# Reordering five places of the instruction queues in a decoder block: norm, similarity, mixture and output products

## The chip, the cores and the metric

The kernel runs on one core of one Trainium2 chip. The metric is the device time of that core in microseconds, as the median of several runs; a profile of one execution stands beside it. A core has five queues of instructions that run beside each other: TensorE (PE, with its weight loads as PEld), VectorE (DVE), ScalarE (ACT), GpSimd (POOL) and SyncE (SP), which issues the transfers. They meet only at semaphores.

## The reference

Six blocks are added one after another onto `x` (4 batches of 256 rows, 256 columns), each on a layer norm of `x`. The three that matter here:

```
x = x + attn0(layernorm(x))          # 16 heads of 128; ends in  out @ o_w.T + o_b
x = x + xattn0(layernorm(x), ctx)    # sim = (h @ kv.T @ kv) * scale; layer norm of sim,
                                     # times gamma, plus beta; softmax; added to x
x = x + ffn0(layernorm(x)):
    h     = relu(x @ W1 + b1)
    alpha = softmax(h @ W2 + b2)              # 8 weights for each row
    vx    = einsum('krd,bsd->bskr', V, x)     # "ranks": 8 experts of rank 64
    uvx   = einsum('kdr,bskr->bskd', U, vx)
    out   = einsum('bsk,bskd->bsd', alpha, uvx)
```

After them come a second self-attention, a latent cross-attention and a mixture of experts, which the change doesn't touch.

## The kernel before

Each engine has one list of instructions, written out by hand in the order in which it runs. The helpers named below each issue a few instructions and the waits ahead of them; an engine whose next instruction waits does nothing behind it. There is no planner: what changes is the order of calls in these lists.

**The end of the first attention** (TensorE, from line 2209). After the loop over the heads, the last head (15) is still to be turned, scored and weighed, and the output projection is put between its steps. `out_heads(t, first, last)` (L2066) adds the products of heads `first` to `last` for the row tile `t` into `bank[t % 2]`; each is two matmul records in the trace. `turn_queries` (L1973) transposes queries and keys, `scores` (L1988) makes the score blocks, VectorE masks them (`mask_scores`, L962), `values` (L2003) weighs the values, and VectorE multiplies in the gate (`gate_out`, L978). VectorE then rotates the context keys (L1068 to L1073) and adds the first output tiles to `X` (`add_out`, L1154). TensorE's `out_tile(2, 0)` uses the bank of tile 0 again, so it waits for the first `add_out`.

**The second and third block, in turns over the batches** (TensorE from line 2227, VectorE from 1162, ScalarE from 1646). For a batch `b`: `ln_stats`, `ln_power` (POOL, L691) and `ln_apply` (L898 to L904) make the norm, `ln_turn` (L1904) transposes it, and ScalarE copies it to `HT` (`ln_columns`, L1485). `context_product`, `context_similarity` (L2058), `similarity(b)` (VectorE, L1083 to L1105), `context_exp(b)` (ScalarE, L1602) and `attend_context(b)` (VectorE, L1111 and L1113) are the cross-attention. In the feed-forward, `ffn_hidden` (L2084), `ffn_ranks` (L2094) and `ffn_logits` (L2103) use the transposed norm. `mixture(b)` is the softmax over 8 logits: VectorE subtracts the maximum (L1126 to L1128), ScalarE's `mixture_exp(b)` (L1622) takes the exponential, and VectorE divides (L1130 to L1133). `ffn_alpha` (L2110) transposes the weights, ScalarE copies them (`mixture_columns`, L1627), `ffn_spread` (L2120) spreads them over the ranks, `weigh(b)` (VectorE, L1141) multiplies, `ffn_out` (L2131) makes the output and `add_mixture(b)` (L1147) adds it to `X`. The calls are numbered by batch and by half, as in `ffn_ranks(2, 0)`.

Two waits matter: the ranks of the next batch use the banks that `weigh` reads,

```
def ffn_ranks(b, n):
    if b:
        pe.wait_ge(fa_ok, 2 * b - 1 + n)      # fa_ok: increased by each half of weigh
```

and a layer norm's transposition waits for its `ln_apply`.

**Fused weights.** `fuse(i)` (L2140, L2148, L2159) on TensorE makes weight products for later blocks, between the turns, into two banks; `keep_fused(i)` (L1634 to L1638) on ScalarE copies them out, and `fuse(i)` waits for the copy `i - 2`.

Of the kernel before, what the change touches and what calls it, by code (L numbers as in the profile page):

```python
# [20 lines left out]
H0, D0, CHUNK = 16, 128, 64  # L21
# [71 lines left out]
def ln_before(s, b):  # L93

    return B + WOVEN.index((s, b)) if s in (1, 2, 3) else B * s + b
# [118 lines left out]
def decoder(nc, a, out):  # L214
    with ExitStack() as kept:
# [7 lines left out]
        def sem(name):  # L223
            return kept.enter_context(nc.semaphore(name))
# [283 lines left out]
        outT_ok = sem("outT_ok")  # L508
# [365 lines left out]
        def _(v):  # L874
            link = Chain(v, dve)

            def ln_stats(s, b, place=None):


                at = TB * b if place is None else place  # L880
                two = slice(at, at + TB)
                for i in range(TB):
                    ins = nc.vector.bn_stats(ln_stat[:, at + i, :], X[:, ds(TB * b + i, 1), :].rearrange("p o c -> p (o c)"))
                link(ins)
                if place is not None:
                    nc.vector.memset(ln_none[:, :], 0.0)
                for i in range(TB):
                    ins = nc.vector.bn_aggr(ln_mv[:, at + i, :], ln_stat[:, at + i, :])
                link(ins)
                nc.vector.tensor_scalar(ln_var[:, two], ln_mv[:, two, 1], LN_EPS, None, ALU.add).then_inc(ln_ve, 1)  # L890

            def ln_apply(s, b, place=None):

                at = TB * b if place is None else place
                two = slice(at, at + TB)
                v.wait_ge(ln_pw, ln_before(s, b) + 1)

                link(nc.vector.scalar_tensor_tensor(out=ln_t[:, two], in0=ln_r[:, two], scalar=-0.5, in1=ln_r[:, two],  # L898
                                                    op0=ALU.mult, op1=ALU.mult))
                link(nc.vector.tensor_tensor(ln_t[:, two], ln_t[:, two], ln_var[:, two], ALU.mult))  # L900
                link(nc.vector.scalar_tensor_tensor(out=ln_rstd[:, two], in0=ln_t[:, two], scalar=1.5, in1=ln_r[:, two],
                                                    op0=ALU.add, op1=ALU.mult))
                for i in range(TB):
                    ins = nc.vector.tensor_scalar(HN[:, at + i:at + i + 1, :], X[:, ds(TB * b + i, 1), :],  # L904
                                                  ln_mv[:, at + i, 0:1], ln_rstd[:, at + i:at + i + 1],
                                                  ALU.subtract, ALU.mult)
                ins.then_inc(ln_h, 1)

            def ln_rows(s, b, place=None):

                ln_stats(s, b, place)
                ln_apply(s, b, place)
# [163 lines left out]
            def similarity(b):  # L1076

                n = b % 2
                v.wait_ge(xs_mm, b + 1)
                if b >= 2:  # L1080
                    v.wait_ge(xs_exp, b - 1)
                for t in range(TB):
                    ins = nc.vector.bn_stats(x_stat[:, t, :], XS[:, t, :])  # L1083
                link(ins)
                for t in range(TB):
                    ins = nc.vector.bn_aggr(x_mv[:, t, :], x_stat[:, t, :])
                link(ins)
                nc.vector.tensor_scalar(x_v[:, 0, :], x_mv[:, :, 1], X0_EPS, None, ALU.add).then_inc(xs_ve, 1)
                for t in range(TB):
                    ins = nc.vector.scalar_tensor_tensor(out=x_sim[:, n, t, :], in0=XS[:, t, :],  # L1090
                                                         scalar=x_mv[:, t, 0:1], in1=gam_row[:, :],
                                                         op0=ALU.subtract, op1=ALU.mult)
                ins.then_inc(xs_free, 1)
                v.wait_ge(xs_pw, b + 1)
                link(nc.vector.scalar_tensor_tensor(out=x_v[:, 2, :], in0=x_v[:, 1, :], scalar=-0.5, in1=x_v[:, 1, :],
                                                    op0=ALU.mult, op1=ALU.mult))
                link(nc.vector.tensor_tensor(x_v[:, 2, :], x_v[:, 2, :], x_v[:, 0, :], ALU.mult))
                link(nc.vector.scalar_tensor_tensor(out=x_v[:, 3, :], in0=x_v[:, 2, :], scalar=1.5, in1=x_v[:, 1, :],
                                                    op0=ALU.add, op1=ALU.mult))
                for t in range(TB):  # L1100
                    ins = nc.vector.scalar_tensor_tensor(out=x_sim[:, n, t, :], in0=x_sim[:, n, t, :],
                                                         scalar=x_v[:, 3, t:t + 1], in1=bet_row[:, :],
                                                         op0=ALU.mult, op1=ALU.add)
                link(ins)
                nc.vector.tensor_reduce(x_nm[:, n, :], x_sim[:, n], AX_X, ALU.max, negate=True).then_inc(xs_nm, 1)  # L1105
# [30 lines left out]
            def weigh(b):  # L1136

                for n in range(2):
                    v.wait_ge(fa_mm, 2 * b + n + 1)
                    v.wait_ge(fx_ok, 2 * b + n + 1)  # L1140
                    nc.vector.tensor_tensor(f_ax[:, 2 * n:2 * n + 2, :], f_vx[:, 2 * n:2 * n + 2, :], FA[n],  # L1141
                                            ALU.mult).then_inc(fa_ok, 1)

            def add_mixture(b):

                v.wait_ge(fo_mm, b + 1)
                nc.vector.tensor_tensor(X[:, TB * b:TB * b + TB, :], X[:, TB * b:TB * b + TB, :], FO, ALU.add).then_inc(fo_read, 1)  # L1147
                v.wait_ge(fo_read, b + 1)
# [44 lines left out]
            mixture(1)  # L1193
            add_mixture(0)
            ln_rows(3, 0)
            similarity(3)
            weigh(1)
            attend_context(3)
            ln_rows(2, 3)
            mixture(2)  # L1200
# [4 lines left out]
            mixture(3)  # L1205
            add_mixture(2)
            ln_stats(3, 2)
            weigh(3)
            ln_apply(3, 2)
            add_mixture(3)  # L1210
            ln_rows(3, 3)

# [268 lines left out]
        def _(act):  # L1481
            def ln_columns(s, b, src):

                act.wait_ge(ln_tr, ln_before(s, b) + 1)
                nc.scalar.copy(HT[:, :, ds(S * b, S)], src[:, :].rearrange("p (k t) -> p k t", k=KT)).then_inc(ln_ht, 1)  # L1485
# [128 lines left out]
            def ranks(b, n):  # L1614

                act.wait_ge(fx_mm, 2 * b + n + 1)
                nc.scalar.copy(f_vx[:, 2 * n:2 * n + 2, :], FX[n]).then_inc(fx_ok, 1)

            def mixture_exp(b):

                act.wait_ge(fl_ex, b + 1)
                nc.scalar.activation(f_al[:, 1], f_al[:, 0], ACT.Exp).then_inc(fl_e, 1)  # L1622
# [6 lines left out]
            def keep_fused(i):  # L1629

                act.wait_ge(wp_mm, i + 1)
                m = WEIGHTS[:i].count(WEIGHTS[i])
                if WEIGHTS[i] == "G":
                    ins = nc.scalar.copy(Gw[:, m], WP[i % 2][:, 0:TILES * P].rearrange("p (o c) -> p o c", o=TILES))  # L1634
                elif WEIGHTS[i] == "A":
                    ins = nc.scalar.copy(A[:, m // KT, m % KT, :], WP[i % 2][:, 0:2 * Q2])
                else:
                    ins = nc.scalar.copy(Mw[:, 2 * m:2 * m + 2, :], WP[i % 2][:, :].rearrange("p (m d) -> p m d", m=2))  # L1638
                ins.then_inc(wp_ok, 1)
# [24 lines left out]
            ranks(1, 0)  # L1664
            ranks(1, 1)
            ln_columns(1, 3, turned)
            keep_fused(0)
            context_out(3)
            keep_next(1, 2)
            mixture_exp(1)  # L1670
            mixture_columns(1)
            ln_columns(2, 2, turned)
            keep_next(3, 4)
# [220 lines left out]
        def _(pe):  # L1894
# [168 lines left out]
            def out_heads(t, first, last):  # L2063

                for h in range(first, last):
                    ins = mm(bank[t % 2][:, 0:D], outT[:, h, t * P:t * P + P], o_w[:, h, :],  # L2066
                             start=(h == 0), stop=(h == H0 - 1))
                if last == H0:
                    ins.then_inc(o_mm, 1)
# [139 lines left out]
            last_head = H0 - 1  # L2209
# [2 lines left out]
            pe.wait_ge(outT_ok, H0)  # L2212
            out_heads(0, 0, H0 // 2)
            turn_queries(last_head, 2, True)
            out_heads(1, 0, H0 // 4)
            turn_queries(last_head, 3, True)
            out_heads(1, H0 // 4, H0 // 2)
            scores(last_head, True)
            pe.wait_ge(outT_ok, 2 * last_head)
            out_heads(0, H0 // 2, last_head)  # L2220
            values_ready(last_head, True)
            values(1)
            out_heads(1, H0 // 2, last_head)
            pe.wait_ge(outT_ok, 2 * H0)
            for t in range(2):
                out_heads(t, last_head, H0)
# [387 lines left out]
```

## Time and profile before

| | |
|---|---|
| median of 3 runs | 892.04 us (890.96 to 892.29) |
| the profiled execution, its own time | 891.27 us |
| its span, first to last instruction | 889.3 us |
| mean granted clock of TensorE | 0.998 of full speed |
| busy share: TensorE, VectorE, ScalarE, GpSimd | 96%, 67%, 54%, 40% |

The stretch that the change touches runs from about 277 to 416 us of the span. An instruction's row gives its start, its time, the engine, the line, what it writes and reads, and in brackets the idle time of the engine just before it with what ended it. Successive matmuls overlap in the records, since their ends are modelled.

### The profile page before, as it was taken

What the parts mean: (1) busy time and instruction counts of PE and PEld (TensorE: products, weight loads), DVE (VectorE), ACT (ScalarE), POOL (GpSimd) and SP (SyncE); (2) the same over time, 40 slices, a digit from 0 to 9 for tenths busy, and PEclk for the clock granted to TensorE, in tenths of its full rate; (3) what the DMA queues carried; (4) which work ended last, traced back from release to release, by engine and by line L of the source; (5) the groups of instructions that cost most, each with busy time, mean ns of one, the idle gap of its engine ahead of it and who ended that gap; (6) DMA issues with size and microseconds to landing.
All of it is one profiled execution on the core that took longest, in us unless ns stands there. A gap on an engine that the chain in (4) does not pass through costs nothing.

```text
span 889.3 us, 18807 instructions
## 1 busy us (share of the span) xinstructions
PE 851.5 (96%) x6660; PEld 712.1 (80%) x6660; DVE 593.0 (67%) x1627; ACT 478.8 (54%) x1568; POOL 357.4 (40%) x304
## 2 busy tenths in 40 slices
PE   4999999999999999899999999999999999999997
PEld 4889999999998888687666656677777768899997
DVE  6577777777774385632656776766677654488887
ACT  3665665656562022334887782666666565533332
POOL 2234333433430010003556595767776664620000
PEclk9999999999999999999999999999999999999999
DMA  4112011120224103410000000000200110000000
GB/s 139 34 34 67 32 56 41 32 65 32 69 108 154 71 1 128 180 36 1 1 1 2 1 2 1 1 1 1 95 1 7 42 49 1 1 2 13 13 12 12
DMA packets 12378, 34.20 MB, mean 38 GB/s; under 512 B 2810, under 2 KB 7866, under 8 KB 11298
## 3 DMA queue, kind: packets, MB, share of 16 engines
q1 hardware_dynamic: 12322, 33.47, 10.9%
q8 instruction: 34, 0.56, 0.3%
q14 instruction: 22, 0.18, 0.1%
HBM read 32.41 MB, written 1.05 MB: 38 GB/s over the span
## 4 chain that ended last, share of the span: by engine, by line
PE 78%; DVE 9%; ACT 4%; POOL 4%; issue 3%; DMA 1%; SPq 0%; DVEq 0%; POOLq 0%
PE bank L1950 15%; PE bank L2379 6%; PE bank L2492 6%; PE bank L2066 6%; PE bank L1962 5%; PE bank L2418 4%; PE bank L2450 3%; PE bank L2442 3%; PE bank L2573 3%; PE bank L2431 3%; PE bank L1973 3%; PE bank L2196 2%; PE bank L2003 2%; PE bank L1988 2%; PE bank L2338 2%
## 5 line engine op out<-in xcount | busy, mean ns | idle before, releaser
L714 POOL TENSOR_TENSOR norm<-norm,half 128x8 f32<-128x8 f32 x32 | 52.6, 1644 | 133.9 <-DVE norm L939 133.9
L1950 PE MATMUL bank<-W_hi,H_hi 128*128 128x384 f32 x256 | 94.5, 369 | 1.7 <-DVE H_lo L923 0.7
L810 POOL TENSOR_TENSOR work<-work,l_rc 128x512 f32<-128x512 f32 x64 | 65.4, 1045 | 61.7 <-DVE l_rc L1303 61.7
L1950 PE MATMUL bank<-W_lo,H_hi 128*128 128x384 f32 x256 | 86.8, 339 | 0.0
L1950 PE MATMUL bank<-W_hi,H_lo 128*128 128x384 f32 x256 | 86.6, 338 | 0.0
L1785 ACT ACTIVATE work<-bank,l_nm 128x256 f32<-128x256 f32 x128 | 59.0, 473 | 41.5 <-DVE l_nm L1297 41.1
L766 POOL TENSOR_TENSOR work<-work,a_rc 128x512 f32<-128x512 f32 x64 | 65.4, 1043 | 39.3 <-DVE a_rc L1233 39.1
L1527 ACT ACTIVATE sq_out<-work 128x128 f32<-128x128 f32 x128 | 38.6, 303 | 55.4 <-DVE work L988 53.1
L1297 DVE TENSOR_REDUCE l_nm<-bank 128x2 f32<-128x512 f32 x64 | 41.2, 686 | 38.2 <-PE bank L2431 38.2
L691 POOL TENSOR_TENSOR ln_r<-ln_var,half 128x2 f32<-128x2 f32 x24 | 16.8, 700 | 123.7 <-DVE ln_var L890 123.5
L1229 DVE TENSOR_REDUCE a_nm<-bank 128x2 f32<-128x512 f32 x64 | 42.9, 674 | 33.4 <-PE bank L2325 33.2
L1738 ACT ACTIVATE work<-bank,a_nm 128x256 f32<-128x256 f32 x128 | 60.5, 511 | 5.9 <-DVE a_nm L1229 5.6
L2066 PE MATMUL bank<-o_w,big 128*128 128x256 f32 x256 | 58.8, 382 | 0.4 <-DVE X L1154 0.4
L1950 PEld LDWEIGHTS bank<-W_hi,H_hi 128*128 128x128 f32 x256 | 48.8, 191 | 6.5 <-issue 4.3
L2066 PEld LDWEIGHTS bank<-o_w,big 128*128 128x128 f32 x256 | 47.4, 190 | 8.0 <-DVE X L1154 1.2
L1534 ACT COPY work<-bank 128x512 f32<-128x512 f32 x64 | 37.2, 582 | 28.8 <-PE bank L1973 28.7
L1265 DVE TENSOR_TENSOR work<-bank,big 128x1024 f32<-128x1024 f32 x32 | 38.8, 1218 | 18.2 <-PE bank L2379 16.7
L1950 PEld LDWEIGHTS bank<-W_lo,H_hi 128*128 128x128 f32 x256 | 49.0, 191 | 0.7
L1950 PEld LDWEIGHTS bank<-W_hi,H_lo 128*128 128x128 f32 x256 | 48.7, 190 | 0.0
L1864 ACT CAST act_hi<-work 128x256 fp32r<-128x256 f32 x48 | 19.5, 407 | 52.2 <-DVE work L1414 52.1
L1792 ACT COPY work<-bank 128x512 f32<-128x512 f32 x64 | 36.6, 599 | 16.7 <-PE bank L2442 16.7
L697 POOL TENSOR_TENSOR W_lo<-HN,W_hi 128x1024 fp32r<-128x1024 f32 x14 | 33.5, 2396 | 28.2 <-ACT W_hi L1495 28.2
(277 smaller groups left out, 2556.6 us busy)
## 6 DMA issues: line engine op xcount, KB each, us to landing
HN<-in_w_head SPq DMA_DIRECT2D x14, 512.0 KB, 3.3
work<-in_qkv_b SPq DMA_DIRECT2D x16, 192.0 KB, 3.5
o_w<-in_o_w SPq DMA_DIRECT2D x1, 2048.0 KB, 10.6
big<-in_wq SPq DMA_DIRECT2D x1, 2048.0 KB, 11.8
o_w<-in_wo_T SPq DMA_DIRECT2D x1, 2048.0 KB, 16.9
big<-in_e_gu SPq DMA_DIRECT2D x1, 2048.0 KB, 7.4
work<-in_wkc SPq DMA_DIRECT2D x1, 1536.0 KB, 6.2
big<-in_qr_T SPq DMA_DIRECT2D x1, 1536.0 KB, 6.5
```

The costliest lines, as they stand in the source:

```text
L714: nc.gpsimd.tensor_tensor(norm[:, 1, a, :], norm[:, 0, a, :], half[:, 0:NT], ALU.pow).then_inc(ss_pow, 1)
L766: nc.gpsimd.tensor_tensor(a_p[:, n % RING], a_p[:, n % RING], a_rc[:, n % RING, :].unsqueeze(2).broadcast_to([P, TB, S]), ALU.mult).then_i ...
L810: nc.gpsimd.tensor_tensor(l_p[:, n], l_p[:, n], l_rc[:, n, :].unsqueeze(2).broadcast_to([P, TB, S]), ALU.mult).then_inc(lp_ok, 1)
L1229: nc.vector.tensor_reduce(a_nm[:, n % RING, :], AS[n % 4], AX_X, ALU.max, negate=True).then_inc(as_nm, 1)
L1297: nc.vector.tensor_reduce(l_nm[:, (2 * s + j) % 4, :], LS[j], AX_X, ALU.max, negate=True).then_inc(ls_nm, 1)
L1738: ins = nc.scalar.activation(a_p[:, n % RING, t, :], AS[n % 4][:, t, :], ACT.Exp, bias=a_nm[:, n % RING, t:t + 1], accum_out=a_sum[:, n % ...
L1785: ins = nc.scalar.activation(l_p[:, n, t, :], LS[j][:, t, :], ACT.Exp, bias=l_nm[:, n, t:t + 1], accum_out=l_sum[:, n, t:t + 1])
L1950: ins = mm(PJ[t % 3][:, 0:3 * D0], x_part[:, k, cols], w_part[:, j, k, 0:3 * D0], start=(k == 0 and m == 0), stop=(k == KT - 1 and m == 2))
L1962: ins = mm(GT[n], w_part[:, j, k, 3 * D0:4 * D0], x_part[:, k, 512 * n:512 * n + 512], start=(k == 0 and m == 0), stop=(k == KT - 1 and m ...
L2066: ins = mm(bank[t % 2][:, 0:D], outT[:, h, t * P:t * P + P], o_w[:, h, :], start=(h == 0), stop=(h == H0 - 1))
L2379: ins = mm(LQ[i % 2][:, :], a_part[:, p % 2, k, o * P:o * P + P], x_part[:, k, 512 * c:512 * c + 512], start=(k == 0 and m == 0), stop=(k ...
L2492: ins = mm(EG[u % 2][:, gu, :], w_part[:, k, gu, :], x_part[:, k, ds(b * S, S)], start=(k == 0 and m == 0), stop=(k == KT - 1 and m == 2))
```

## The change

Five edits, all of them of order; the work is the same and so are the semaphores and their counts.

1. VectorE: `weigh(1)` goes ahead of `similarity(3)` instead of behind it.
2. VectorE: `ln_apply(3, 2)` goes ahead of `weigh(3)`.
3. ScalarE: `mixture_exp(1)` goes ahead of `keep_fused(0)`, `context_out(3)` and `keep_next(1, 2)`.
4. TensorE: between the last two `turn_queries`, tile 1 takes 7 heads instead of 4. Between the last of these and `scores`, it takes 3 heads (7, 8 and 9) instead of 4 (4 to 7), and behind `values` 5 heads instead of 7.
5. TensorE: the wait for `outT_ok >= 2 * last_head`, which says that head 14 is written, moves ahead of heads 7 to 9 of tile 1.

```diff
@@ VectorE
             ln_rows(3, 0)
+            weigh(1)
             similarity(3)
-            weigh(1)
             attend_context(3)
@@
             ln_stats(3, 2)
+            ln_apply(3, 2)
             weigh(3)
-            ln_apply(3, 2)
             add_mixture(3)
@@ ScalarE
             ln_columns(1, 3, turned)
+            mixture_exp(1)
             keep_fused(0)
             context_out(3)
             keep_next(1, 2)
-            mixture_exp(1)
             mixture_columns(1)
@@ TensorE
             out_heads(0, 0, H0 // 2)
             turn_queries(last_head, 2, True)
-            out_heads(1, 0, H0 // 4)
+            out_heads(1, 0, H0 // 2 - 1)
             turn_queries(last_head, 3, True)
-            out_heads(1, H0 // 4, H0 // 2)
+            pe.wait_ge(outT_ok, 2 * last_head)
+            out_heads(1, H0 // 2 - 1, H0 // 2 + 2)
             scores(last_head, True)
-            pe.wait_ge(outT_ok, 2 * last_head)
             out_heads(0, H0 // 2, last_head)
             values_ready(last_head, True)
             values(1)
-            out_heads(1, H0 // 2, last_head)
+            out_heads(1, H0 // 2 + 2, last_head)
             pe.wait_ge(outT_ok, 2 * H0)
```

## Rows read from the trace of the kernel before

**Rows 1.** Windows: busy us of each engine, granted clock, DMA share, GB/s.
```profile
360.00:380.00 20.00, 15.89 (x99) 13.33 (x97) 13.11 (x50) 7.56 (x19) 2.09 (x3) 1.00 0.27 115
```

**Rows 2.** Timeline of TensorE, 360 to 375 us, around the first two gaps.
```profile
356.26 3.62 PE L2131 MATMUL bank<-f_wvu,work 128*128 128x256 f32 x16
...
360.39 1.60 PE L2140 MATMUL bank<-big 128*128 128x128 f32 x12
363.38 0.40 PE L2110 MATMUL bank<-ident,f_aw 128*40 128x128 f32 x2 [1.39 <-DVE f_aw L1133]
...
365.01 1.13 PE L2120 MATMUL bank<-work,f_sel 8*128 8x256 f32 x8
...
367.51 1.89 PE L2084 MATMUL bank<-HT,f_w 128*128 128x256 f32 x8
372.13 1.99 PE L2094 MATMUL bank<-HT,f_wvu 128*128 128x256 f32 x8 [2.72 <-DVE work L1141]
```

**Rows 3.** Timeline of TensorE around the third gap, near 403 us.
```profile
400.95 1.57 PE L2148 MATMUL bank<-work,big 128*128 128x192 f32 x8
403.72 0.63 PE L1904 MATMUL bank<-ident,HN 128*128 128x128 f32 x4 [1.20 <-DVE HN L904]
```

**Rows 4.** Timeline of VectorE, 356 to 378 us.
```profile
356.70 0.17 DVE L1128 TENSOR_TENSOR f_al<-f_al,f_st 128x16 f32<-128x16 f32 x1
362.66 0.17 DVE L1130 TENSOR_REDUCE f_st<-f_al 128x2 f32<-128x16 f32 x1 [5.79 <-ACT f_al L1622]
...
363.24 0.68 DVE L1147 TENSOR_TENSOR X<-X,bank 128x512 f32<-128x512 f32 x1
...
367.24 0.75 DVE L1083 BATCH_NORM_STATS2 x_stat<-bank 128x6 f32<-128x256 f32 x2
...
371.40 1.27 DVE L1141 TENSOR_TENSOR work<-work,bank 128x512 f32<-128x512 f32 x2
...
377.05 0.17 DVE L1126 TENSOR_TENSOR f_al<-bank,f_b 128x16 f32<-128x16 f32 x1
```

**Rows 5.** Timeline of ScalarE, the two exponentials.
```profile
362.41 0.22 ACT L1622 ACTIVATE f_al<-f_al 128x16 f32<-128x16 f32 x1
...
371.52 0.51 ACT L1602 ACTIVATE work<-work,x_nm 128x256 f32<-128x256 f32 x1 [1.23 <-DVE x_nm L1105]
```

**Rows 6.** Timeline of TensorE in the next turns.
```profile
381.81 0.38 PE L2110 MATMUL bank<-ident,f_aw 128*40 128x128 f32 x2
...
386.36 1.89 PE L2084 MATMUL bank<-HT,f_w 128*128 128x256 f32 x8
388.09 1.89 PE L2094 MATMUL bank<-HT,f_wvu 128*128 128x256 f32 x8
```

**Rows 7.** Timelines of GpSimd and VectorE ahead of the third gap.
```profile
399.22 0.70 POOL L691 TENSOR_TENSOR ln_r<-ln_var,half 128x2 f32<-128x2 f32 x1 [15.14 <-DVE ln_var L890]
...
401.05 1.29 DVE L1141 TENSOR_TENSOR work<-work,bank 128x512 f32<-128x512 f32 x2 [1.92 <-PE bank L2120]
402.25 0.15 DVE L898 SCALAR_TENSOR_TENSOR ln_t<-ln_r 128x2 f32<-128x2 f32 x1
```

**Rows 8.** Timeline of TensorE at the end of the first attention.
```profile
282.64 3.29 PE L2066 MATMUL bank<-o_w,big 128*128 128x256 f32 x14
285.86 1.16 PE L2003 MATMUL bank<-work 64*64 64x64 f32 x64
286.95 4.15 PE L2066 MATMUL bank<-o_w,big 128*128 128x256 f32 x18
291.55 3.72 PE L2066 MATMUL bank<-o_w,big 128*128 128x256 f32 x16 [0.45 <-DVE X L1154]
```

**Rows 9.** Timeline of VectorE at the end of the first attention.
```profile
282.38 1.63 DVE L962 SCALAR_TENSOR_TENSOR work<-bank,norm_r,mask 128x64 f32<-128x64 f32 x8 [5.33 <-PE bank L1988]
287.09 1.29 DVE L978 TENSOR_TENSOR big<-bank,work 128x512 f32<-128x512 f32 x2 [3.09 <-PE bank L2003]
...
291.09 0.74 DVE L1154 TENSOR_TENSOR X<-X,bank 128x256 f32<-128x256 f32 x2
```

## The prediction, made before the changed kernel was run

> **What bounds the kernel now.** The page comes first: TensorE is busy for 96% of the span, so it is the bound, and an edit is worth what it takes away from or adds to TensorE's gaps. The windows by stage then show where gaps lie in the stretch that is edited: between 360 and 380 us TensorE works 15.9 of 20 us at the full granted clock, while VectorE works 13.1 and ScalarE 7.6 [rows 1]. Third come the timelines of TensorE: each gap names what ended it. There are three in the feed-forward turns: 1.39 us ahead of `ffn_alpha(1)`, ended by VectorE's `f_aw`; 2.72 us ahead of `ffn_ranks(2, 0)`, ended by `weigh(1)` [rows 2]; and 1.20 us ahead of the transposition of norm (3, 2), ended by its `ln_apply` [rows 3]. A fourth, 0.45 us at 291 us, lies where the output products are edited and was ended by `add_out(0)` [rows 8]. The reader is to see that each of the edits 1 to 3 points at one of the first three, and that edit 4 lies ahead of the fourth. Times below are those of the trace of before, without the shift that edit 4 gives to all that follows it.
>
> How long a gap is depends on how it is read. The idle figure ends at a matmul's modelled end, which in a steady stream overlaps the next start. From start to start, `ffn_hidden` to `ffn_ranks` takes 388.09 - 386.36 = 1.73 us where nothing waits [rows 6] and 372.13 - 367.51 = 4.62 us at the second gap [rows 2]: 2.9 us lost against 2.72 idle. By the same overlap of 0.16 us the first is 1.55 and the third 1.36. The sum is 5.3 us by idle figures and 5.8 by starts; I take the starts, as the end of a stream is what is modelled. The Trainium skill says the same of the ends (Perfetto Trace Analysis, section Tensor Engine Instruction): TensorE's reported end is an estimate from the instruction's size, and the drain isn't observed; by its rule alone the sum would go by starts too.
>
> **Edit 3, the exponential.** VectorE has the logits less their maximum ready at 356.70 + 0.17 = 356.87 and then waits 5.79 us for an exponential of 0.22 us [rows 4, 5], because ScalarE first waits for three fused products and one context product on TensorE. Moved ahead, it ends at about 357.1, and VectorE's second half (362.66 to 363.24, 0.58 us [rows 4]) is through at 357.7. TensorE finishes the fused products at 361.99 by its record, 361.84 by the overlap [rows 2], and finds `f_aw` written: gap 1 goes, 1.55 us. What is queued behind the moved instruction is `keep_fused(0)`, which now waits until 357.1; `fuse(2)` is what needs it, and that begins over 3 us later. So the wait costs nothing; if VectorE came more than those 3 us later, each further us would be TensorE's.
> `add_mixture(0)` now waits for `ffn_out(0)`, whose record ends at 356.26 + 3.62 = 359.88 [rows 2], and starts at 359.9 instead of 363.24. Its norm (3, 0) is through 4.0 us later as before (363.24 to 367.24 [rows 4]), at 363.9.
>
> **Edit 1, the ranks weighed.** In the old order `similarity(3)` runs from 367.24 and `weigh(1)` can only start at 371.40 [rows 4], though the spread that it needs began at 365.01 and took 1.13 us [rows 2]. In the new one the spread begins 365.01 - 363.38 = 1.63 us behind `ffn_alpha(1)`, at 363.5, and ends at 364.6. VectorE is free at 363.9, waits 0.7 us for it, and has both halves at 365.9. `ffn_ranks(2, 0)` is reached at 372.13 - 1.55 - 2.9 = 367.7, 1.8 us later: gap 2 goes, 2.9 us, and with it a refill of 0.1 behind it (the ranks' record of 1.99 us against 1.89 in the steady turn [rows 2, 6]).
> What is late next? Behind `weigh(1)` VectorE has `similarity(3)`, now from 365.9 instead of 367.24. Its exponential starts 371.52 - 367.24 = 4.28 us later [rows 4, 5], at 370.2, and `mixture(2)` 377.05 - 371.52 = 5.5 us behind that, at 375.7. On ScalarE that exponential stands ahead of the copies of the ranks; these are needed at `ffn_spread(2)` only, some 8 us later. `mixture(2)` needs its two halves and an exponential, 0.6 + 0.3 + 0.6 = 1.5 us (an estimate from the 0.58 us and the 0.22 us above), so `f_aw` is written at 377.2. TensorE comes to `ffn_alpha(2)` at 381.81 - 4.55 = 377.26 [rows 6]. This is level: it costs between nothing and, if that chain is as much as one short step longer, 0.3 us. I take nothing. In the kernel before the same chain had over 2 us to spare; that reserve is what the gain is paid with, and it bounds it.
>
> **Edit 2, norm ahead of weighing.** GpSimd has the power ready at 399.22 + 0.70 = 399.92, but VectorE stands before `weigh(3)` until 401.05 and starts `ln_apply(3, 2)` at 402.25 [rows 7]. In the new order it runs in the 1.92 us in which VectorE waited, from 399.95, and lasts 403.72 - 402.25 = 1.5 us at most, to 401.4. TensorE reaches the transposition at 402.52 by its record's end [rows 3]: gap 3 goes, 1.36 us. `weigh(3)` ends 0.4 us later than before, at 402.7; it is needed by `ffn_out(3)`, behind that transposition and two fused products, so it is not on the path.
>
> **Edits 4 and 5, the output products.** Between `turn_queries(15, 2)` and `values`, TensorE did 4 + 4 + 7 = 15 heads' products; now 7 + 3 + 7 = 17. One costs 4.15 / 9 = 0.46 us by record, 0.44 less the overlap [rows 8]. So `values`, `gate_out` and all of VectorE's work behind it come 0.9 us later. Was there a wait in that stretch for the two heads to fill? The masks ended at 282.38 + 1.63 = 284.01 [rows 9] and `values` started at 285.86 directly behind the products [rows 8]; no record between 282.64 and 291.10 shows idle time, and VectorE waited for TensorE both times (5.33 and 3.09 us [rows 9]). There was none. Behind `values`, 5 heads instead of 7 are left to cover VectorE's chain: gate at 287.09, rotation, `add_out` at 291.09 [rows 9]. TensorE's sum of work is the same, so it still gets to tile 2 at 291.10, and finds `add_out(0)` at 291.55 + 0.9. The gap grows from 0.45 to about 1.35 us: a loss of 0.9 us. The bounds are nothing (if something unseen is filled) and 0.92. The moved wait for head 14 costs nothing: `gate_out(14)` is issued in the loop's last pass, ahead of the norm of head 15 for which both turns wait.
>
> **Sum.** Against the profiled execution of 891.27 us: -1.55 - 2.9 - 0.1 - 1.36 + 0.9 = -5.0, which gives 886.3. The median of the runs shown is 0.8 above that execution, so the forecast for the median is 892.04 - 5.0 = 887.0. What follows at 416 us starts with TensorE's own projections and keeps its waits as they were, so the gain is carried to the end. By idle figures it would be 5.3 - 0.9 = 4.4 and 887.6.
>
> **The rivals.**
> - *The output products cost nothing.* The four gains alone: -5.9, 886.1. For it: nothing in the rows. 8%.
> - *A new wait at `ffn_alpha(2)` or behind it.* The DVE chain over `similarity(3)` and two exponentials is level with TensorE. Were it 0.3 to 1.5 us longer, -4.7 to -3.5: 887.3 to 888.5. Against it: each length is taken from rows. 12%.
> - *The gain is given back later.* The stages from 416 us on could be held by something that isn't moved, as GpSimd's bias addition or a transfer, so that 3 to 5 us are lost again: 890 to 892. Against it: those start from events of TensorE or VectorE that move too. 7%.
> - *Slower: TensorE's clock.* Edit 4 makes the gap at 291 us three times as long. If the granted clock fell there to 1.2 GHz, each us of work until it rose would take one more, and the kernel would be slower by over 0.2% from 5.0 + 1.8 = 6.8 us of such work on: above 893.8. Against it: the clock stays at its 2.4 GHz level through the stretch that holds the gaps of 1.39 and 2.72 us, both longer [rows 1, 2]. The Trainium skill (TensorE: Matmul & The Clock Gate, section Part 1: The HAM clock gate) has the array at half rate after it was idle; no row here shows such a fall. 4%.
> - *The forecast.* 69%.
>
> **The numbers.** From no change this kernel can be told by about 0.2%, 1.8 us. Forecast, first and second rival are faster by more: 89%; of the third most is within it: 7%; the clock is slower: 4%. The range must hold the forecast, the first two rivals and the spread of the runs (1.1 us below the median, 0.3 above): 885.5 to 888.9. The forecast's own range is 886.3 to 887.9.
>
> **What would show it.** In the profile after: no idle time ahead of L2110 near 363 us, and VectorE's wait at L1130 there under 1 us; L2094 behind L2084 without a gap; L1904 near 398 us likewise; and ahead of the L2066 group at 292 us an idle time of 1.3 us. The last is the step that I'd most like to see. It would be wrong if `values` did not come later, or if an idle time at L2110 near 374 us showed that the chain over `similarity(3)` is longer than its rows.

## The result, and the profile after

| | before | after |
|---|---|---|
| median of 6 runs | 891.75 us (890.86 to 892.94) | 884.40 us (883.35 to 885.19) |
| profiled execution, own time | 891.27 us | 884.98 us |
| its span | 889.3 us | 883.2 us |
| mean granted clock in it | 0.998 | 1.000 |

The change is faster: ratio 0.9921, interval 0.9911 to 0.9931, which is 7.35 us. The forecast was 5.0 us and 887.0, with a range that ended at 885.5. So the direction was right and the size too small by a third. (The forecast was counted from the first three runs of the kernel before, whose median is 0.29 us above that of all six.)

The timeline of TensorE in the changed kernel, where [rows 2] had the first two gaps:

```profile
361.56 1.60 PE L2140 MATMUL bank<-big 128*128 128x128 f32 x12
363.00 0.38 PE L2110 MATMUL bank<-ident,f_aw 128*40 128x128 f32 x2
...
364.62 1.13 PE L2120 MATMUL bank<-work,f_sel 8*128 8x256 f32 x8
...
367.12 1.89 PE L2084 MATMUL bank<-HT,f_w 128*128 128x256 f32 x8
368.85 1.89 PE L2094 MATMUL bank<-HT,f_wvu 128*128 128x256 f32 x8
370.57 0.95 PE L2103 MATMUL bank<-f_w,work 128*128 128x8 f32 x8
```

No row carries a bracket: both gaps are gone, and `ffn_ranks` starts 1.73 us behind `ffn_hidden`, as in the turn in which nothing waited [rows 6]. The transposition of norm (3, 2), which waited 1.20 us [rows 3], stands now directly behind the fused products, and so does `ffn_alpha(2)`:

```profile
378.43 0.38 PE L2110 MATMUL bank<-ident,f_aw 128*40 128x128 f32 x2
...
397.57 1.57 PE L2148 MATMUL bank<-work,big 128*128 128x192 f32 x8
398.97 0.60 PE L1904 MATMUL bank<-ident,HN 128*128 128x128 f32 x4
```

VectorE in the same stretch, to be held against [rows 4]:

```profile
358.46 0.17 DVE L1130 TENSOR_REDUCE f_st<-f_al 128x2 f32<-128x16 f32 x1 [0.28 <-ACT f_al L1622]
...
361.08 0.69 DVE L1147 TENSOR_TENSOR X<-X,bank 128x512 f32<-128x512 f32 x1 [1.96 <-PE bank L2131]
...
365.78 1.29 DVE L1141 TENSOR_TENSOR work<-work,bank 128x512 f32<-128x512 f32 x2 [0.60 <-PE bank L2120]
366.98 0.76 DVE L1083 BATCH_NORM_STATS2 x_stat<-bank 128x6 f32<-128x256 f32 x2
...
378.06 0.26 DVE L1133 TENSOR_TENSOR f_aw<-f_al,f_st 128x16 f32<-128x16 f32 x2
```

The wait for the exponential fell from 5.79 to 0.28 us. The last row is the level race of the prediction: `f_aw` is written at 378.32 and TensorE takes it at 378.43, 0.1 us of reserve.

At the end of the first attention, against [rows 8]; the first row has an idle time ahead of the turn that both kernels have:

```profile
277.54 0.63 PE L1973 MATMUL bank<-ident,HN 128*128 128x128 f32 x4 [1.09 <-DVE HN L950]
...
283.94 3.29 PE L2066 MATMUL bank<-o_w,big 128*128 128x256 f32 x14
287.16 1.16 PE L2003 MATMUL bank<-work 64*64 64x64 f32 x64
...
292.86 3.50 PE L2066 MATMUL bank<-o_w,big 128*128 128x256 f32 x15 [1.31 <-DVE X L1154]
```

The idle time ahead of tile 2 grew from 0.45 to 1.31 us, as forecast (1.35).

**Where the time went.** The span is 6.1 us shorter. Cut at rows that both traces have, it divides so:

| stretch | before | after | difference |
|---|---|---|---|
| start to the turn of the last head's queries (277.11, 277.54) | 277.11 | 277.54 | +0.43 |
| from there to the first projection (L2196; 416.27, 411.49) | 139.16 | 133.95 | -5.21 |
| to the transposition at 530.71, 526.06 | 114.44 | 114.57 | +0.13 |
| to the latent query products at 556.08, 550.03 | 25.37 | 23.97 | -1.40 |
| to the end of the span | 333.22 | 333.17 | -0.05 |

The stretch that the change touches gave 5.21 us; the sum had 5.0. The surprise is the fourth line: 1.40 us in a stage whose instructions are the same in both kernels. The timeline of TensorE in the kernel before, at its start:

```profile
530.71 1.08 PE L1904 MATMUL bank<-ident,HN 128*128 128x128 f32 x4 [1.33 <-DVE HN L904]
531.72 1.94 PE L2353 MATMUL bank<-big,work 128*32 128x256 f32 x16
```

and in the changed one:

```profile
526.06 0.63 PE L1904 MATMUL bank<-ident,HN 128*128 128x128 f32 x4 [1.33 <-DVE HN L904]
526.62 1.07 PE L2353 MATMUL bank<-big,work 128*32 128x256 f32 x16
```

The gap ahead is the same 1.33 us; the work behind it takes nearly twice as long in the kernel before. Its windows of 1 us (the window and its length, busy us of TensorE, its weight loads, VectorE, ScalarE and GpSimd, then the granted clock, the DMA share and GB/s):

```profile
530.00:531.00 1.00, 0.29 (x2) 0.33 (x3) 1.00 (x3) 0.00 (x0) 0.00 (x0) 0.86 0.00 0
531.00:532.00 1.00, 1.00 (x8) 0.59 (x10) 1.00 (x4) 0.81 (x3) 0.68 (x1) 0.50 0.00 0
532.00:533.00 1.00, 1.00 (x12) 0.39 (x8) 0.42 (x1) 1.00 (x6) 1.00 (x2) 0.50 0.00 0
533.00:534.00 1.00, 1.00 (x10) 0.41 (x3) 0.18 (x1) 1.00 (x4) 0.94 (x2) 0.50 0.00 0
534.00:535.00 1.00, 1.00 (x10) 0.96 (x9) 0.04 (x1) 0.57 (x2) 1.00 (x2) 0.94 0.00 0
```

The granted clock is at 0.50, the 1.2 GHz level, from inside the idle time until 534.1, and then back at 2.4 GHz. In the changed kernel it stays at 1.00:

```profile
525.00:526.00 1.00, 0.00 (x0) 0.00 (x0) 0.96 (x4) 0.14 (x1) 0.00 (x0) 1.00 0.00 0
526.00:527.00 1.00, 0.94 (x12) 0.70 (x16) 1.00 (x3) 0.45 (x2) 0.32 (x1) 1.00 0.00 0
```

So the kernel before had a cost in it that the forecast took for fixed. Behind the longer gap of 2.72 us the clock of the same trace stayed at 1.00 [rows 1]. The experiments ask how large this cost is over many runs, and whether it belongs to the gaps.

### The profile page after: what moved, and what is told of

Same layout as the page of the kernel before. It is cut to its first block, busy times and chain, and to the rows that moved or that the text cites. A ratio compares the mean times of both kernels' runs of the same rounds, so it can differ in the third digit from the quotient of the medians.

```text
span 883.2 us, 18807 instructions
## 1 busy us (share of the span) xinstructions
PE 849.5 (96%) x6660; PEld 711.5 (81%) x6660; DVE 593.6 (67%) x1627; ACT 477.8 (54%) x1568; POOL 357.0 (40%) x304
## 4 chain that ended last, share of the span: by engine, by line
PE 80%; DVE 9%; ACT 4%; POOL 3%; issue 3%; DMA 1%; SPq 0%; DVEq 0%; POOLq 0%
PE bank L1950 15%; PE bank L2379 6%; PE bank L2492 6%; PE bank L2066 6%; PE bank L1962 5%; PE bank L2418 4%; PE bank L2450 3%; PE bank L2442 3%; PE bank L2573 3%; PE bank L2431 3%; PE bank L1973 3%; PE bank L2196 2%; PE bank L2003 2%; PE bank L1988 2%; PE bank L2338 2%
```

## The experiments

Theory A: the queues gave 5.2 us, and the rest is falls of the granted clock behind gaps of TensorE, which the kernel before has and the changed one hasn't. Its rivals: the output products brought the missing part (B), one of edits 1 to 3 did (C), or the falls have nothing to do with gaps (D). Beside each kernel the one before was run on the same chip: 43 runs in three sittings (e1 to e4, e5 to e8, e9 to e12) with medians of 891.40, 891.77 and 890.93 us. Each run lists its mean granted clock. Over these 43:

| mean clock of the run | runs | mean time |
|---|---|---|
| 0.998 | 22 | 890.86 us |
| 0.996 | 6 | 891.71 us |
| 0.995 | 11 | 892.24 us |
| 0.994 | 4 | 893.62 us |

None is at 1.000. The changed kernel is at 1.000 in all its 11 runs (six, and five in e9), with a mean of 884.35 us.

The mean covers the whole span, also the stretch behind the last matmul. In the traces of e4, e7, e10 and e12 the clock is at 0.50 there, while TensorE has nothing left to do. So in e12, whose last matmul starts at 875.31:

```profile
876.00:877.00 1.00, 0.00 (x0) 0.00 (x0) 0.50 (x2) 0.00 (x0) 0.00 (x0) 0.92 0.00 0
877.00:878.00 1.00, 0.00 (x0) 0.00 (x0) 0.00 (x0) 0.00 (x0) 0.00 (x0) 0.50 0.57 195
```

This is the whole of its 0.999, and in e10 such an end takes 1.45 us of clock, 0.0016 of the span. A run at 0.998 or 0.999 without a trace may therefore have lost no matmul time; the place of a fall is known only for the runs with a trace, one for each kernel and two for the changed one.

**e1: edits 1 to 3 alone.**

The changed kernel with edits 4 and 5 undone:

```diff
             turn_queries(last_head, 2, True)
-            out_heads(1, 0, H0 // 2 - 1)
+            out_heads(1, 0, H0 // 4)
             turn_queries(last_head, 3, True)
-            pe.wait_ge(outT_ok, 2 * last_head)
-            out_heads(1, H0 // 2 - 1, H0 // 2 + 2)
+            out_heads(1, H0 // 4, H0 // 2)
             scores(last_head, True)
+            pe.wait_ge(outT_ok, 2 * last_head)
             out_heads(0, H0 // 2, last_head)
             values_ready(last_head, True)
             values(1)
-            out_heads(1, H0 // 2 + 2, last_head)
+            out_heads(1, H0 // 2, last_head)
```

> The changed kernel with its output products in the old order (edits 1 to 3 alone). Theory A (the queues gave 5.2 us between 277 and 416 us, of which the output products took 0.9 away, and the rest of the measured gain is a fall of the granted clock near 530 us that the changed kernel doesn't have): the first projection of the second self-attention starts 0.9 us earlier than in the changed kernel, counted from the turn of the last head's queries; the idle time ahead of the output product of tile 2 is 0.45 us and not 1.3. The total is 0.9 us below the changed kernel, 883.5, if the clock stays up, and 1.4 more if it falls. Rival B (the output products themselves brought the part that the forecast missed): the same stage is about 1.4 us longer than in the changed kernel and the total 885.8, with the clock up.

Measured: 882.23 us, the mean clock 1.000 and 0.998 in two runs each. From the turn to the first projection (275.81 to 408.88) 133.07 us against 133.95: 0.88 less. The idle time ahead of tile 2 is 0.45 us again. The total is 1.3 below what was expected. In this profile the turn comes 1.7 us earlier (275.81 against 277.54), ahead of everything that differs; the changed kernel itself reaches it at 277.54 in one profile and at 276.71 in the other (e9), so part of this is spread between executions. Why the rest is there is open. Rival B falls: edits 4 and 5 cost 0.9 us.

**e2: edits 4 and 5 alone**, on the kernel before: the diff of e1 with its signs turned round.

> The kernel before with edits 4 and 5 alone. Theory A: 0.9 us slower in the stage from 277 to 416 us, by an idle time of 1.35 us instead of 0.45 ahead of tile 2; the total 892.6 with the clock falling near 530 us as in the kernel before, 891.2 without. Rival B: about 1.4 us faster in that stage.

Measured: 892.93 us, ratio 1.0017 (1.0006 to 1.0028), mean clocks 0.994 to 0.997. The idle time ahead of tile 2 is 1.31 us. The stage took 141.51 us, 2.35 more and not 0.9, because here the clock fell behind the gap of 2.73 us (373 to 376 us): 1.47 us on top of 0.88. It fell again at 427 to 430 us, behind an idle 0.75 us, and not near 530 us, although the idle 1.33 us is there (a transposition at 534.31). So the products cost 0.88 us in the stage, as theory A has it, and rival B falls a second time; the falls came at other places than theory A expected.

**e3: the output products the other way**, against the changed kernel.

```diff
             out_heads(0, 0, H0 // 2)
+            out_heads(1, 0, 3)
             turn_queries(last_head, 2, True)
-            out_heads(1, 0, H0 // 2 - 1)
+            out_heads(1, 3, 5)
             turn_queries(last_head, 3, True)
-            pe.wait_ge(outT_ok, 2 * last_head)
-            out_heads(1, H0 // 2 - 1, H0 // 2 + 2)
+            out_heads(1, 5, 7)
             scores(last_head, True)
-            out_heads(0, H0 // 2, last_head)
+            pe.wait_ge(outT_ok, 2 * last_head)
+            out_heads(1, 7, 11)
             values_ready(last_head, True)
             values(1)
-            out_heads(1, H0 // 2 + 2, last_head)
+            out_heads(0, H0 // 2, last_head)
+            out_heads(1, 11, last_head)
```

> Edits 1 to 3, with the output products put the other way: 3 heads of tile 1 go ahead of the turn of the last head's queries, into the idle 1.09 us there, and only 2 + 2 + 4 heads stand between that turn and the values, so that these come earlier; the other 12 follow the values. Theory A: the idle 1.09 us ahead of the turn goes to nothing and so does the one ahead of tile 2, since VectorE's chain behind the values starts some 3 us earlier against TensorE: 2.4 us less than the changed kernel in the stage to 416 us, total 882.0 with the clock up. Rival B (more heads ahead of the values are what helps): slower than the changed kernel.

Measured: 882.31 us, mean clock 0.998 in all 4 runs. The timeline of TensorE:

```profile
275.15 0.60 PE L1973 MATMUL bank<-ident,HN 128*128 128x128 f32 x4
...
288.01 2.21 PE L2066 MATMUL bank<-o_w,big 128*128 128x256 f32 x9 [0.15 <-DVE X L1154]
```

The idle 1.09 us ahead of the turn is gone, and 0.15 us is left ahead of tile 2. From the first output product to the first projection it takes 136.41 us (270.30 to 406.71), against 138.76 in the changed kernel (272.73 to 411.49): 2.35 less, as expected. It is the two idle times that went, 1.09 us ahead of the turn and 1.31 less 0.15 ahead of tile 2. The total shows less of it (2.0 us), and in the profiled run the clock falls near 521 us.

**e4: the gap near 530 us filled, in the kernel before.**

```diff
                     pe.wait_ge(ao_read, b)
+                    for _ in range(10 if b == 3 else 0):
+                        nc.tensor.transpose(bank[1][:, 0:P], ident[:, :], ident[:, :])
                     ln_turn(4, b - 1, bank[1], 0, 0)
```

> The kernel before with 10 more transposes of the identity, into the bank that the next transposition overwrites, in the idle 1.33 us of TensorE near 530 us (results unchanged). Theory A: that gap is what the granted clock falls after; filled, the clock stays up, the 10 transposes hide in the gap, and the kernel is 1.4 us faster, 890.3. Rival D (the fall comes from something else than that gap): the clock still falls and the time is as before, 891.8.

Measured: 890.06 us, ratio 0.9992 (0.9980 to 1.0003). The idle time shrinks to 0.24 us and the transposition behind it takes 0.63 us, not 1.08:

```profile
529.33 1.25 PE L2400 MATMUL bank<-ident 128*128 128x128 f32 x10
530.83 0.63 PE L1904 MATMUL bank<-ident,HN 128*128 128x128 f32 x4 [0.24 <-DVE HN L904]
```

Six of 12 runs are at a clock of 0.999 with a mean of 889.59 us, 1.2 under the 0.998 group of the kernel before in the same sitting (890.82). The clock missing in the trace of one of the six lies behind the last matmul, from 885.8 us on. Five of the 12 are still at 0.995 or 0.996. So by their clock this gap's fall is gone in these six, and in the five another cause is left. The medians are not told apart by this run; e8 is the stronger test.

**e5, e6, e7: edits 1, 3 and 2 one at a time**, each as in the diff of the change.

> The kernel before with edit 1 alone (weigh(1) ahead of similarity(3)). Theory A, now with the clock as a term of its own (a gap of TensorE is at times followed by a stretch at half of the granted clock, which costs 1.4 us each time): the idle 2.72 us ahead of the ranks of batch 2 goes, 3.0 us, the other gaps stay. Runs with a mean clock of 0.998 take 887.8; and the runs at 0.994 to 0.996, which the kernel before has in 10 of 23, become rare, since the longest gap is gone. Rival C (the part that the forecast missed is the queues': one of the edits 1 to 3 gives more than its gap): over 4 us at an equal mean clock.

> The kernel before with edit 3 alone (mixture_exp(1) ahead of the fused copies). Theory A: the gap ahead of ffn_alpha(1) goes, 1.55 us, and since all of VectorE's work behind it comes 3.3 us earlier, the gap ahead of the ranks of batch 2 shrinks from 2.72 to about 1.1 us: 3.3 us together, so that edits 1 and 3 overlap (4.6 together, not 6.3). 887.5 at a mean clock of 0.998. Rival C: another sum, at an equal mean clock.

> The kernel before with edit 2 alone (ln_apply(3, 2) ahead of weigh(3)). Theory A: the gap ahead of that norm's transposition goes, 1.4 us, nothing else moves: 889.4 at a mean clock of 0.998, and runs with a lower clock as often as in the kernel before. Rival C: over 2.5 us at an equal clock.

| | median | mean clock of the runs | from the turn to the first projection |
|---|---|---|---|
| e5, `weigh(1)` first | 887.12 us | 1.000 in 4, 0.998 in 1 | 137.16 (-2.00) |
| e6, exponential first | 887.55 us | 0.998 in 5 | 135.59 (-3.57) |
| e7, norm first | 887.58 us | 1.000 in 5, 0.993 in 1 | 141.15 in the 0.993 run |

e5 was expected at 3.0 and gave 2.0. Its trace has a new gap, at `ffn_alpha(2)`:

```profile
363.11 0.40 PE L2110 MATMUL bank<-ident,f_aw 128*40 128x128 f32 x2 [1.38 <-DVE f_aw L1133]
379.54 0.40 PE L2110 MATMUL bank<-ident,f_aw 128*40 128x128 f32 x2 [0.83 <-DVE f_aw L1133]
```

That is the second rival of the prediction, the chain over `similarity(3)`: without edit 3, `weigh(1)` pushes it back by 1.2 us. e6 gave 3.6 against 3.3 expected (0.97 us left of the second gap). The three edits together give 6.09 (e1). None of them gives over 0.3 us more in the queues than its gaps, so rival C falls. Yet in the total both e5 and e7 are faster than their queues explain: e5 by 4.65 us in the median where its queue gave 2.0; e7 removes 1.4 us of gap and its five runs at 1.000 have a mean of 887.66, 3.2 less than the 0.998 group of the kernel before (4.1 less than the three such runs of its own sitting). Of this 1.4 us is the gap and 1.4 us the price of a fall near 530 us, which a run at 1.000 can't have, although the gaps of 1.33 and 2.73 us are still there; the rest is not explained. Its profiled run is the sixth, in which both falls came, the first of them longer:

```profile
371.22 2.64 PE L2094 MATMUL bank<-HT,f_wvu 128*128 128x256 f32 x8 [2.73 <-DVE work L1141]
373.66 1.72 PE L2103 MATMUL bank<-f_w,work 128*128 128x8 f32 x8
375.22 3.76 PE L2094 MATMUL bank<-HT,f_wvu 128*128 128x256 f32 x8
```

The second half of the ranks takes 3.76 us where the changed kernel's takes 1.97. From these ranks to `ffn_alpha(3)` it is 29.49 us (371.22 to 400.71) against 26.15 in the kernel before (372.13 to 398.28): this fall cost 3.3 us.

**e8: two gaps filled, in the kernel before**, as in e4 and with this as well:

```diff
             ffn_hidden(2)
+            for _ in range(22):
+                nc.tensor.transpose(bank[7][:, 0:P], ident[:, :], ident[:, :])
             ffn_ranks(2, 0)
```

> The kernel before with its order unchanged, but TensorE kept busy with transposes of the identity in two gaps: 22 ahead of the ranks of batch 2 (gap of 2.72 us, of which nothing is gained for the queues, since what ends the wait is unchanged) and 10 near 530 us (gap of 1.33 us). Results unchanged. Theory A: the clock falls behind these two gaps are gone, the mean clock is 0.999 to 1.0 in nearly all runs and the median is 2 us less than the kernel before, 889.3, with a narrower spread. Rival D (the falls of the clock don't come from the gaps): spread, clocks and median as before.

Measured: 889.24 us, ratio 0.9970 (0.9959 to 0.9981), mean clocks 0.999 to 1.000 in 6 of 7 runs. The queues gain nothing in the edited stretch (from the turn to the first projection 139.01 us against 139.16), the order is that of the kernel before and TensorE does 32 transposes more, and still the kernel is 2.5 us faster. Nothing but the clock is left to explain that, and rival D falls. The one run at 0.998, the profiled one, has its fall at a third place, behind an idle 0.75 us at 425.79 us. In the trace of the kernel before the same 0.75 us at 425.61 us is followed by none.

**e9 to e12: does the clock stay up by the order, or by when the gap comes?** e9 is the changed kernel again. e10 has 14 transposes more in it, 1.5 us, at a place where TensorE has no gap:

```diff
+            pe.wait_ge(ln_ht, ln_before(3, 2))
+            for _ in range(14):
+                nc.tensor.transpose(bank[7][:, 0:P], ident[:, :], ident[:, :])
             turn(3, 2)
             fuse_next(18, 19)
```

e11 is e10 with the fill of e4, and e12 is e3 with that fill.

> The changed kernel once more, beside the next three on one chip, as their reference. Theory A: 884.4 us, mean clock 1.0 in nearly all runs, although it still has the idle 1.33 us near 526 us.

> The changed kernel with 14 more transposes of the identity (0.11 us each, 1.52 us) ahead of the transposition of norm (3, 2), so that all that follows comes 1.5 us later, with the same order and the same gaps. Theory E (whether the granted clock falls behind the gap of 1.33 us depends on when the gap comes, not on what the queues do): at this place the kernel with the exponential's edit alone had the fall in 5 of 5 runs, so the clock is 0.998 and the time 884.4 + 1.5 + 1.4 = 887.3. Rival F (the changed order itself keeps the clock up): clock 1.0 and 885.9.

> The same, with the gap near 528 us filled with 10 transposes as well. Theory E: the clock stays at 1.0 and the time is 885.9, 1.4 less than the run without the fill. Rival G (the delay costs more than 1.5 us for a reason of the queues): no difference to the run without the fill.

> The kernel with edits 1 to 3 and the output products early (3 heads ahead of the turn, 12 behind the values), with the gap near 521 us filled with 10 transposes. It ran at 882.3 with a mean clock of 0.998 in all runs; Theory A: filled, 1.0 and 880.9, the fastest of all, 2.4 us of queue work and nothing else below the changed kernel. Rival D: 882.3, the clock at 0.998 as without the fill.

| | median | mean clock of the runs |
|---|---|---|
| e9 | 884.34 us (883.70 to 884.69) | 1.000 in 5 |
| e10 | 886.50 us (883.88 to 887.22) | 0.996, 0.998 in 3, 1.000 |
| e11 | 885.16 us (884.89 to 886.43) | 0.998 in 2, 0.999 in 2, 1.000 |
| e12 | 880.93 us (880.26 to 881.64) | 0.998, 0.999 in 3 |

e10 is the order of the changed kernel with 14 transposes in it, and its mean clock is under 1.000 in 4 of 5 runs against 0 of 11. The median rose by 2.2 us and not by 2.9: three runs are 2.2 to 2.9 us above e9, the other two (884.48 and 883.88 us) lie within its range, so not even the added 1.5 us shows in them, and one of these is at 0.998. The profiled run fell at another place than expected, behind 0.75 us of idle time near 421 us:

```profile
421.58 3.68 PE L2196 MATMUL bank<-HT,a_w 128*128 128x256 f32 x8 [0.75 <-DVE work L1220]
```

(1.99 us in a row of that kind at the full clock). At 528.37 us, the place that theory E named, the clock of this run stays at 1.00. So a fall came to the changed order too, and rival F, that the order itself keeps the clock up, has nothing left for it; but theory E, that the time at which the gap comes decides, is not shown. e11 is 1.3 us under e10, 0.8 above e9 where 1.5 was put in; but three of its runs at 0.998 or 0.999 (884.89 to 885.16 us) lie below the 885.9 us expected without a fall, so the listed mean isn't a price by itself. e12 is the fastest kernel, 880.93 us, ratio 0.9887 (0.9870 to 0.9904), 1.4 under e3 of another sitting and 3.4 under the changed kernel of the same one. Of these 3.4, 2.36 lie between the first output product and the first projection, as in e3, and 0.96 ahead of the first output product (270.94 against 271.90 us), where the two kernels are the same.

## Why the prediction was wrong

By its own steps:

- **Edit 3 and gap 1**: right. The wait for the exponential is 0.28 us, the gap is gone, `keep_fused(0)` held up nobody.
- **Edit 1 and gap 2**: right. The ranks follow `ffn_hidden` in 1.73 us. The level race at `ffn_alpha(2)` ended with 0.1 us to spare, and e5 shows that it was a real bound: there it cost 0.83 us. The sum's 3.0 us holds only with edit 3 beside it.
- **Edit 2 and gap 3**: right, 1.4 us.
- **Edits 4 and 5**: right, 0.88 us lost (e1, e2), by the gap that was named.
- **The sum for the stretch**: 5.0 against 5.21 measured.
- **The step that failed** is the one that carried the sum to the end: "What follows at 416 us starts with TensorE's own projections and keeps its waits as they were, so the gain is carried to the end." The waits did stay, but the clock behind them did not. The mean clock of the kernel before is under 1.000 in each of its 43 runs, that of the changed one in none of 11. Over the 43 it is 0.9966, so 0.0034 x 889 = 3.0 us of clock is missing from a run. In the profiled run the missing clock is 1.7 us by the windows at 530 to 535 us and the cost 1.40, a ratio of 0.8; so on average some 2.5 us, an estimate and an upper one, as part of it may lie behind the last matmul. With 5.2 that makes 7.7 where 7.35 was measured and 6.6 in the sitting of e9. The runs at 0.998 make it without an average: 890.86 - 884.35 = 6.5, and 5.21 + 1.40 = 6.6.
- **The clock rival had the wrong sign.** I asked whether the change could bring a fall, and read the clock only where the gaps of the edited stretch were [rows 1]. The mean of 0.998 in the table of before already said that one lay somewhere: 0.002 x 889 = 1.8 us. It was to be looked for, with its gap, and its going counted as a gain. Nor did my argument against this rival hold, that the clock had stayed up behind gaps of 1.39 and 2.72 us: that was one trace, and in the traces of e2 and e7 it fell behind the same gap of 2.73 us.

Why the fall near 530 us goes away is open. Filling its gap takes it away (e4, e8). With the gap left as it is, the traces show this, in order of the time at which the transposition behind it starts:

| trace | transposition | idle ahead | fall behind it | earlier falls in the trace |
|---|---|---|---|---|
| e3 | 521.17 | 1.33 | yes | |
| e1 | 523.33 | 1.33 | no | |
| e9 | 525.31 | 1.50 | no | |
| the changed kernel | 526.06 | 1.33 | no | |
| e6 | 527.21 | 1.33 | yes | |
| e10 | 528.37 | 1.33 | no | near 421 |
| e5 | 528.41 | 1.33 | no | |
| before | 530.71 | 1.33 | yes | |
| e7 | 531.86 | 1.33 | yes | near 372 |
| e2 | 534.31 | 1.33 | no | near 373 and 427 |

The gap's length doesn't sort them, and no limit of time does. The Trainium skill (TensorE: Matmul & The Clock Gate, section Part 1: The HAM clock gate) says that the array's default state is the throttled one and that activity releases it, at half of 2.4 GHz or all of it and nothing between; the trace agrees, with 0.50 and 1.00 in the windows (the values between stand where it changed within one). By that page what activity a gap leaves is judged by a monitor that runs freely and isn't reset when a kernel starts, so that one kernel would have the fall in some runs and not in others. The runs agree for e1, e5 and e7, which have runs at 1.000 and below it. Two kernels are more regular than that: 43 of 43 runs of the kernel before are below 1.000 and 0 of 11 of the changed one. What makes them so no run here shows.

## What to carry to other kernels

A gap of TensorE has two prices: its own length, and at times a fall of the granted clock behind it, here 1.4 us for a gap of 1.3 us and up to 3.3 us for one of 2.7. A mean clock a little under 1 in the table of a kernel can be time that an edit elsewhere wins or loses, so find its place in windows of 1 us before summing edits, see whether matmuls run there, and keep it as a term of both signs. Where a gap couldn't be closed, filling it with transposes during the idle time cost nothing in the queues here and took its fall away (2.5 us in e8 for two gaps). And what is given to an engine to do before a bottleneck's wait (heads ahead of the values) is not free when another engine's chain starts from that wait: here three heads moved into an idle time, and fewer between it and the values, were worth 2.35 us.

## What the runs showed of the hardware

- The granted clock fell behind idle times of TensorE as short as 0.75 us (e2, e8, e10), 1.33 us (before, e3, e6, e7) and 2.73 us (e2, e7), to 0.50 each time. By the windows it stayed there for about 3.4 us while TensorE worked on, and in one case (e7) for 6.8. Such a fall of 3.4 us cost 1.4 to 1.8 us of time (1.40 before, 1.47 in e2, 1.56 in e10, 1.79 in e8, each against the same stretch of a trace without it).
- The same idle times were also followed by no fall: 0.75 us (before, at 425.61), 1.33 us (the changed kernel, e1, e2, e5, e10), 1.50 us (e9) and 2.72 us (before). A shift of 0.2 us separates two traces with different outcomes (0.75 us at 425.61 in the kernel before, none; at 425.79 in e8, a fall).
- The clock also fell behind the last matmul, where it costs nothing but lowers the listed mean (e4, e7, e10, e12).
- Transposes of a constant tile into a bank that is about to be overwritten, 0.11 to 0.13 us each, were enough to hold the clock in the gaps that they filled (e4, e8, e11, e12).
